# First attention layer: bias and minimum in one instruction a head, output projection as three products of rounded halves

### Which function is being tuned?

```
q = x @ W_q; k = context @ W_k; v = context @ W_v            # 16 heads of 64
scores = q k^T / 8 + bias * 2^-(head + 1)                    # bias: one 128 x 128 matrix
attn = softmax(scores)
out = (attn v, heads side by side) @ W_out + b_out           # 1024 -> 256
x = x + tanh(gate) * out
```

### What was edited?

In the first layer alone:

- The bias matrix is scaled for all 16 heads once, ahead of the first group (`sides`, 16 products on DVE). In `read_scores` one fused instruction a head adds the scaled bias, writes the sum and writes the minimum of each row; the separate reduction is gone. ACT's exponentials wait for these instructions themselves. The wait for the exponentials of two units ago moves ahead of the additions.
- `W_out` is loaded into one of the buffers of the raw weights (free when the v weights are split; SP waits for that), behind the rest of x, and split into `wo_hi` (ACT) and `wo_lo` (DVE).
- `evac_heads` writes a rounded `oT`, and a new step of DVE, `heads_lo`, subtracts it from `psV` and writes the rest to `o_lo`, once a step. `weigh_values` and `project_out` wait for this (`s_ol`) in place of `s_oT`.
- `project_out` makes three products of rounded halves for each chunk in place of one in float32.

```diff
+        raw_wo = qT[:, 1].rearrange("p h n -> p (h n)").rearrange("p (c n) -> p c n", c=HP) if first else wo
...
-            sp.dma_start(wo[:], d["L0_xattn_W_out" if first else "L1_xattn_Wo"].rearrange("(c p) n -> p c n", p=P)
-                         ).then_inc(s_late, 16)
...
                 sp.dma_start(t.x[:, 2 * GT:NB], d["x"][2 * GT:NB].rearrange("b p d -> p b d")).then_inc(t.s_rest, 16)
+            if first:
+                sp.wait_ge(s_w["v"], 18)
+                sp.dma_start(raw_wo, d["L0_xattn_W_out"].rearrange("(c p) n -> p c n", p=P)).then_inc(s_late, 16)
             sp.wait_ge(s_rwz, 1)
...
                     if first:
-                        act.wait_ge(s_min, at(g, UG, u + 1))
+                        act.wait_ge(s_read, at(g, UG, u + 1))
...
                 for j in range(8, NJ):
                     evac_job(0, 0, j)
+                if first:
+                    act.wait_ge(s_late, 32)
+                    a.activation(wo_hi[:], raw_wo, ACT.Copy).then_inc(s_wos, 1)
...
                     if first:
+                        if has(g, u, 2):
+                            ve.wait_ge(s_exp, at(g, UG, u - 1))
+                        settle(ve)
                         for h in range(HU):
                             odd, i = divmod(h, 2)
                             head = (u % UT) * HU + 2 * i + odd
-                            ins = v_.scalar_tensor_tensor(out=s[:, h], in0=t.side[:], scalar=-2.0 ** -(head + 1),
-                                                          in1=psS[:, odd, u % 2 * 2 + i], op0=ALU.mult, op1=ALU.add)
+                            ins = v_.tensor_tensor_reduce(out=s[:, h], in0=psS[:, odd, u % 2 * 2 + i], in1=sides[:, head],
+                                                          scale=1.0, scalar=3.0e38, op0=ALU.add, op1=ALU.min,
+                                                          accum_out=mn[:, u % 2, h:h + 1])
                         ins.then_inc(s_read, 1)
-                        if has(g, u, 2):
-                            ve.wait_ge(s_exp, at(g, UG, u - 1))
-                        ve.wait_ge(s_read, at(g, UG, u + 1))
-                        v_.tensor_reduce(mn[:, u % 2], s, AX, ALU.min).then_inc(s_min, 1)
...
+            def heads_lo(g, w):
+                u = 2 * w
+                if first and has(g, u, 4):
+                    half = (w - 2) % 2
+                    ve.wait_ge(s_oT, at(g, UG // 2, w - 1))
+                    v_.tensor_tensor(o_lo[:, half * 4:half * 4 + 4], psV[:], oT[:, half * 4:half * 4 + 4].bitcast(F32),
+                                     ALU.subtract).then_inc(s_ol, 1)
+
+            def w_out_lo():
+                ve.wait_ge(s_wos, 1)
+                v_.tensor_tensor(wo_lo[:], raw_wo, wo_hi[:].bitcast(F32), ALU.subtract).then_inc(s_wos, 1)
...
                 read_scores(g, 2 * w + 1)
+                heads_lo(g, w)
                 invert(g, 2 * w + 1)
...
                     split_in(0, x_hi, x_lo, s_xT)
+                    w_out_lo()
                     ve.wait_ge(t.s_rest, 16 * 6)
+                    for head in range(H):
+                        ins = v_.tensor_scalar(sides[:, head], t.side[:], -2.0 ** -(head + 1), None, ALU.mult)
+                    ins.then_inc(s_sides, 1)
+                    ve.wait_ge(s_sides, 1)
                     return
...
-                        pe.wait_ge(s_oT, at(g, UG // 2, u // 2 - 1))
+                        pe.wait_ge(s_ol if first else s_oT, at(g, UG // 2, u // 2 - 1))
...
-                    pe.wait_ge(s_oT, at(g, UG // 2, 4 * i // 2 + 2))
+                    pe.wait_ge(s_ol if first else s_oT, at(g, UG // 2, 4 * i // 2 + 2))
...
                     for c in range(HP):
-                        ins = mm(psM[:, 0], oT[:, c], wo[:, c], start=c == 0, stop=c == HP - 1)
+                        if first:
+                            ins = split_product(nc.tensor, psM[:, 0], oT[:, c], o_lo[:, c], wo_hi[:, c], wo_lo[:, c],
+                                                c == 0, c == HP - 1)
+                        else:
+                            ins = mm(psM[:, 0], oT[:, c], wo[:, c], start=c == 0, stop=c == HP - 1)
                     ins.then_inc(s_wo, 1)
```

More of the change, by code:

```diff
@@ L197, in attention @@
         w_lo = {w: m.sb(L + f"w{w}_lo", [P, DC, INNER], F32R) for w in "kvq"}
-        wo = m.sb(L + "wo", [P, HP, D])
+        if first:
+            wo_hi = m.sb(L + "wo_hi", [P, HP, D], F32R)
+            wo_lo = m.sb(L + "wo_lo", [P, HP, D], F32R)
+        else:
+            wo = m.sb(L + "wo", [P, HP, D])
         ctx = m.sb(L + "ctx", [P, GT, D])
@@ L212, in attention @@
         raw = {w: ap.rearrange("p (c n) -> p c n", c=DC) for w, ap in raw.items()}
+        raw_wo = qT[:, 1].rearrange("p h n -> p (h n)").rearrange("p (c n) -> p c n", c=HP) if first else wo
         S = m.sb(L + "S", [P, 4, HU, P])
         PT = m.sb(L + "PT", [P, 2, HU, P])
-        oT = m.sb(L + "oT", [P, HP, P])
+        oT = m.sb(L + "oT", [P, HP, P], F32R if first else F32)
+        if first:
+            o_lo = m.sb(L + "o_lo", [P, HP, P], F32R)
         stats = m.sb(L + "stats", [P, GT, 6])
@@ L251, in attention @@
         s_oT = sem(L + "heads_evacuated")
+        if first:
+            s_ol = sem(L + "heads_lo_made")
+            s_wos = sem(L + "w_out_split")
         s_wo = sem(L + "output_projected")
@@ L269, in attention @@
         else:
-            s_min = sem(L + "min_ready")
+            sides = m.sb(L + "sides", [P, H, P])
+            s_sides = sem(L + "sides_scaled")
         zeros = m.sb(L + "zeros", [P, 512])
@@ L408, in _ @@
                         sp.dma_start(t.affine[:, i, :], d[name].rearrange("(c p) -> p c", p=P)).then_inc(t.s_rest, 16)
-            sp.dma_start(wo[:], d["L0_xattn_W_out" if first else "L1_xattn_Wo"].rearrange("(c p) n -> p c n", p=P)
-                         ).then_inc(s_late, 16)
+            if not first:
+                sp.dma_start(wo[:], d["L1_xattn_Wo"].rearrange("(c p) n -> p c n", p=P)).then_inc(s_late, 16)
             if first:
                 sp.dma_start(t.x[:, 2 * GT:NB], d["x"][2 * GT:NB].rearrange("b p d -> p b d")).then_inc(t.s_rest, 16)
+            if first:
+                sp.wait_ge(s_w["v"], 18)
+                sp.dma_start(raw_wo, d["L0_xattn_W_out"].rearrange("(c p) n -> p c n", p=P)).then_inc(s_late, 16)
             sp.wait_ge(s_rwz, 1)
@@ L595, in evac_job @@
                     act.wait_ge(s_sc, at(g, WG, -WG))
+                if first and g == 1 and j == 8:
+                    act.wait_ge(s_wos, 2)
                 if begun(g, 2) and j == 4:
@@ L1130, in project_out @@
                         pe.wait_ge(s_late, 32)
+                        if first:
+                            pe.wait_ge(s_wos, 2)
                     for c in range(HP):
-                        ins = mm(psM[:, 0], oT[:, c], wo[:, c], start=c == 0, stop=c == HP - 1)
+                        if first:
+                            ins = split_product(nc.tensor, psM[:, 0], oT[:, c], o_lo[:, c], wo_hi[:, c], wo_lo[:, c],
+                                                c == 0, c == HP - 1)
+                        else:
+                            ins = mm(psM[:, 0], oT[:, c], wo[:, c], start=c == 0, stop=c == HP - 1)
                     ins.then_inc(s_wo, 1)
```

### Where does the old version spend its time?

How to read it: one execution, slowest core, us unless ns; L and a number is a source line. 1 busy time by engine, 2 the same in 40 slices (tenths; PEclk the granted TensorE clock), 3 DMA queues, 4 the chain that set the end, 5 groups by cost and what they waited for, 6 DMA issues and landing times. The chain is left out here.

```text
span 2069.0 us, 43982 instructions
## 1 busy us (share of the span) xinstructions
PE 1844.2 (89%) x14851; PEld 1661.0 (80%) x14851; DVE 1313.0 (63%) x3669; ACT 998.1 (48%) x2467; POOL 609.7 (29%) x730
## 2 busy tenths in 40 slices
PE   5999999999998399966999999999999379999991
PEld 5888888888886288855888888888887379999991
DVE  3677777787777333334887878777877345555545
ACT  3776766767766133324555455454455133333330
POOL 0013223223223300013334333434341254444420
PEclk9999999999999699987999999999999689999996
DMA  6688001001100299972222111111110142222106
GB/s 207 240 273 273 27 26 46 30 25 38 37 18 31 94 290 298 296 252 88 97 89 92 40 45 46 47 41 46 48 37 12 63 157 91 92 76 82 54 30 251
DMA packets 133982, 213.43 MB, mean 103 GB/s; under 512 B 16766, under 2 KB 84897, under 8 KB 133840
## 3 DMA queue, kind: packets, MB, share of 16 engines
q1 hardware_dynamic: 106448, 147.89, 21.4%
q0 software_dynamic: 23040, 59.58, 9.0%
q10 hardware_dynamic: 4352, 4.20, 0.6%
HBM read 111.88 MB, written 103.68 MB: 104 GB/s over the span
## 5 line engine op out<-in xcount | busy, mean ns | idle before, releaser
L486 POOL DMA_INDIRECT buf<-a_rxn,a_disp x192 | 199.9, 1041 | 254.4 <-DVE comb L871 90.5
L1132 PE MATMUL a_psM<-a_wo,a_oT 128*128 128x256 f32 x1024 | 234.1, 381 | 4.4 <-ACT a_oT L638 1.4
L617 ACT ACTIVATE a_S<-a_S,a_mn 128x128 f32<-128x128 f32 x512 | 198.9, 396 | 68.7 <-DVE a_mn L907 68.7
L1132 PEld LDWEIGHTS a_psM<-a_wo,a_oT 128*128 128x128 f32 x1024 | 191.5, 190 | 35.5 <-issue 3.4
L887 DVE TENSOR_TENSOR a_S<-a_S,a_rz 128x512 f32<-128x512 f32 x256 | 177.3, 693 | 8.8
L81 PE MATMUL e_psH<-e_x_hi,e_w_hi 128*128 128x256 f32 x640 | 182.5, 285 | 0.0
L82 PE MATMUL e_psH<-e_x_lo,e_w_hi 128*128 128x256 f32 x640 | 179.2, 280 | 0.0
L83 PE MATMUL e_psH<-e_x_hi,e_w_lo 128*128 128x256 f32 x640 | 179.2, 280 | 0.0
L81 PE MATMUL a_psP<-a_c_hi,a_wk_hi 128*128 128x256 f32 x512 | 155.7, 304 | 9.1 <-DVE a_c_lo L763 9.1
L81 PE MATMUL a_psP<-a_x_hi,a_wq_hi 128*128 128x256 f32 x512 | 156.9, 306 | 5.2 <-DVE a_x_lo L763 5.2
L1095 PE MATMUL a_psT<-ident,a_S 128*128 128x128 f32 x1024 | 139.3, 275 | 17.8 <-DVE a_S L887 17.8
(11 more groups left out here) (185 smaller groups left out, 4840.9 us busy)
## 6 DMA issues: line engine op xcount, KB each, us to landing
buf<-a_zeros SPq DMA_DIRECT2D x16, 1320.0 KB
buf<-a_zeros SPq DMA_DIRECT2D x16, 1024.0 KB
e_rows<-buf SPq DMA_DIRECT2D x64, 256.0 KB, 3.9
e_w_in<-in_L_ffn_w SPq DMA_DIRECT2D x64, 256.0 KB, 3.3
y<-e_y SPq DMA_DIRECT2D x64, 256.0 KB, 3.1
a_ctx<-in_ctx SPq DMA_DIRECT2D x32, 256.0 KB
e_w_out<-in_L_ffn_w SPq DMA_DIRECT2D x64, 128.0 KB, 3.8
y<-a_zeros SPq DMA_DIRECT2D x32, 256.0 KB, 2.3
```

Source lines behind the costliest of these rows:

```text
L486: g_.indirect_dma_start(out=buf, out_offset=bass.IndirectOffsetOnAxis(ap=disp[:, par, i, k:k + 1], axis=0), in_=rxn[:, par, i], in_offset= ...
L617: ins = a.activation(s[:, h], s[:, h], ACT.Exp, bias=mn[:, u % 2, h:h + 1], scale=-1.0, accum_out=z[:, u % 2, h:h + 1])
L1132: ins = mm(psM[:, 0], oT[:, c], wo[:, c], start=c == 0, stop=c == HP - 1)
```

### How long did it take before?

| | before |
|---|---|
| median of 3 runs | 2073.33 us (2072.45 to 2074.62) |
| the profiled execution | 2070.71 us; span from first to last instruction 2069.0 us |
| busy, whole span | PE 1844.2 us (89%), DVE 1313.0 (63%), ACT 998.1 (48%), POOL 609.7 (29%) |
| output projection, both layers | L1132: 1024 records on PE, 234.1 us |
| bias addition, first layer | L901: 512 on DVE, 111.8 us |
| minimum, first layer | L907: 128 on DVE, 87.8 us |
| ACT's wait for the minimum | L617: 68.7 us |

### Faster or slower?

Change in run time: -0.8%.

The changed kernel takes 2056.82 us (median, 2056.39 to 2058.12); the kernel before, taken with it, 2073.97 (2072.45 to 2075.82). The ratio is 0.992, with a 95% interval from 0.9908 to 0.9932: 17.1 us less. The forecast was 2056.4.

A forecast was written before the change was run, and what follows sets the result against it. PE bounds the first layer, DVE next. Start +4.3, group 0 -0.7, group 1 -1.3, groups 2 to 14 -18.5, tail -0.7: -16.9, giving 2056.4 us as median; own range 2047 to 2066, with rivals' near parts 2045 to 2078.

The forecast's parts named there:

- What bounds the kernel: First layer, 177 to 500 us: PE sets the pace, busy 319.60 of 323; DVE's stretch decides how much gain is kept.
- The output projection: PE, per tile: 24 rounded products at 0.12 make 2.88 us, saving 0.67 in step 1 and 0.77 in step 3.
- The price of a unit: DVE bias and minimum for four heads: 0.28 us a head, a (us per unit) = 1.12, 0.39 less than now.
- Rival A: DVE: minimum written within the fused instruction, 0.20 a head, a = 0.80 us per unit; 2045.4 us; chance 0.12.
- rivals B: DVE: accumulating costs what it does on ACT, 0.40 a head, a = 1.60 us per unit; 2086 us; chance 0.18.
- C: DVE: a head at 0.33 to 0.37 us, gain and loss cancel to within 0.2%; 2073 us; chance 0.14.
- cap: Most a group can gain, from PE's own terms: 0.67 + 0.77 + 0.21 + 0.42 = 2.07 us.
- the tail: End of the first layer, where DVE leads: eight shorter units, six low halves, two projections, together -0.7 us.
- Group 0: First group of the first layer: one output projection, -0.7 us.
- The low halves: DVE, once a step, 0.61 us: PE waits about 0.7 at step 2's weighing, none at the output projection.
- The start: Ahead of the first group: splitting output weights and scaling the side matrix on DVE, +4.3 us, bounds 3.5 and 5.1.
- rival D: Start: weight loads land after 46.5; 5 late would give 2061 us; within the forecast's spread, no separate chance.

The follow-up runs named there:

- the split alone: Changed kernel with the old DVE bias additions and separate minimum reduction put back, keeping the three-product output projection and low halves: 2092.16 us, ratio 1.0092 to the kernel before.
- a = 1.125: Changed kernel with one more DVE reduction, over 205 elements and never read, in each unit of 4 heads (a: us per unit): 2063.33 us, ratio 0.9953.
- 1.535: Changed kernel with one more DVE reduction, over 608 elements and never read, in each unit (us per unit): 2096.49 us, ratio 1.0112.
- the low halves in their better place: Low halves made ahead of a step's second unit, output weights also split early: changed kernel 2047.37 us; with the old bias and reduction 2082.95 us.

### Why was the prediction right, step by step?

**What bounds the kernel.** Right. PE is full in the first layer and DVE's stretch through steps 1 and 2 decides how much arrives; the split alone, with 61 us of "idle" DVE and a group 0.7 longer (0.4 without a jump), shows that it is this stretch and not the busy share. DVE's longest wait before, which the prediction doesn't name, doesn't change this. It lies in step 0, outside that stretch; between 180 and 560 it reads:

```profile
DVE a_rmx L806 <- PE a_psM L1175: 19.7, 9, 2.4
```

**The output projection.** The saving was put at 0.67 and 0.77 of a group; it is about 0.6 and 0.68, since a tile takes 2.97 (2.95 in step 1 of most groups), not 2.88. The 24 products do start every 0.12, but the weighing follows the last one only after 0.21.

**The price of a unit.** The term that was mis-sized: 0.28 a head, measured 0.21, a = 1.12 against 0.845. The mechanism was half right. The accumulator is written by an instruction of its own, as I expected, of 82 ns, the spacing of the short instructions that I took for nearest. But it starts at the same moment as the next fused instruction and adds 0.01 to the pitch, not 0.08. Rival A had the price, 0.20, though not the reason; rivals B (0.40) and C (0.33 to 0.37) fall with it. The copies of the side matrix came at 0.14 each instead of 0.20, 2.25 for the 16.

**Why the sum still held.** With a = 0.845 the prediction's own formula reaches its cap, 2.07 a group, and comes near rival A's 2045. Measured are 1.55 a group. The cap was too high: PE's own terms give 1.18 for the projections and 0.61 for the waits, and the low half keeps 0.23 of these: 1.56. Every second group has 0.2 more, from the longer wait of 0.42; the prediction took this wait, read in one group, for all of them. The three groups behind a jump lose about 0.4. So two errors of opposite sign met: the unit was cheaper, and PE had less to give back. The kernel with a = 1.125, the price the prediction had taken, shows the rest. It gains 8.8, not 16.9: a group gives 1.15, not 1.42, and the tail costs 4.0 where the sum had -0.7 (its terms add to -0.8; by the stages of that trace, 628.2 for group 15 and 665.8 for the last projection). The tail is the term that failed: the prediction counted only DVE's busy time there, while the low halves stand on the chain to the last projection. PE's waits for them in the tail of the changed kernel, 620.2 to 654.4:

```profile
PE a_psM L81 <- DVE a_o_lo L937: 4.6, 3, 1.6
PE a_psV L1145 <- DVE a_o_lo L937: 3.1, 3, 1.6
```

The shorter units, too, are worth less in the tail than the sum had them: with the fused instruction alone it is 2.0 shorter (31.5 against 33.5), where eight units of 0.66 would give 5.3. PE's timeline at the last projection, in the changed kernel and in the one before:

```profile
654.35 0.38 PE L81 MATMUL a_psM<-a_wo_hi,a_oT 128*128 128x256 f32 x1 [1.43 <-DVE a_o_lo L937]
```

```profile
672.23 3.72 PE L1132 MATMUL a_psM<-a_wo,a_oT 128*128 128x256 f32 x16 [0.70 <-ACT a_oT L638]
```

The 0.4 us by which the forecast missed the changed kernel is better than its terms deserve. Group 0 gave 2.0, not 0.7: PE isn't full in it (32.1 of 34 before), so the shorter units count there as well (with the fused instruction alone it is 1.0 shorter).

**The low halves.** Right in place and in kind between 177 and 500: a wait at step 2's weighing and none at the projection, 0.23 in most groups and 0.6 in three, where the prediction had 0.7 at its own price; at that price the trace shows 0.7 behind the jumps and 0.43 to 0.52 elsewhere. In the tail it was wrong: there PE waits for them at the projection too.

**The start.** Right: +4.2 for +4.3, with smaller copies and a later first norm as the errors. The loads were in time (upper half at 46.74 without a wait), so rival D falls.

**A rule that speaks against the change.** The Trainium skill, VectorE: DVE Perf Modes, Rules for kernel authors, advises against fusing and for few operations. Here eight instructions (four in the program) replace five and a unit is 0.66 shorter; the trace disagrees with the rule for passes of 128 to 512 elements, where the elements cost more than the instruction. The remark on the same page of the Trainium skill that an operation that writes out its accumulator counts as two instructions (Two Vector instructions with no wait between them) agrees with the trace, which shows both.

**Not foreseen.** The jump of DVE's loop. It cost the changed kernel about 0.4 for each of three groups, which puts the mean group (38.30) above those without a jump (38.2). What a gap of about 3 costs grows with the length of DVE's stretch: 0.1 with the fused instruction alone, 0.4 in the changed kernel, 0.7 at a = 1.125, 1.2 with the split alone and 1.8 at 1.535.

### What carries over to other kernels?

Price an edit on a second engine by the stretch in which the first engine waits for it, not by that engine's busy share: with the low halves in their better place the same split costs 10 us with the old unit and brings 12 with the new one. A sum that comes out right is no proof of its terms; put the assumed price into the kernel and time it. Work that is made once at the start belongs in the idle time of the engine, not where it was easy to write, and a loop's jump on an engine near the critical path should be looked for in the waits under "issue".

### What did the runs show of the hardware that I had not expected?

**An accumulator's read starts with the next instruction on DVE, and ahead of it on ACT.** On DVE the read of 82 ns starts with the next fused pass; the pitch of 128x128 fused passes is 0.21, of additions without an accumulator 0.20. On ACT the read of 194 ns starts 0.29 behind the start of its exponential, and the next exponential starts 0.09 into it: a pitch of 0.39. What the read costs ACT no run here separates. From ACT's timeline of the kernel before:

```profile
49.96 0.39 ACT L617 ACTIVATE a_S<-a_S,a_mn 128x128 f32<-128x128 f32 x1
50.25 0.19 ACT L617 ACTIVATION_READ_ACCUMULATOR a_S<-a_S,a_mn 128x1 f32 x1
50.34 0.39 ACT L617 ACTIVATE a_S<-a_S,a_mn 128x128 f32<-128x128 f32 x1
```

**A jump back costs DVE from 0.3 to 5.4.** In the first layer of the kernel before it was at most 0.4; in the second layer 2.9; in both layers of the changed kernel 3.0 and 2.6; 4.8 to 5.4 after the second loop had been moved by writing out the first, and 2.6 to 2.8 after moving it on by 64 instructions. Moving the first loop by 128 changed nothing. The Trainium skill, Runtime: NRT & Kernel Launch, Instruction fetch mechanics, says that a taken branch to an instruction outside the two blocks that are held has to wait for a fetch. The runs agree that the jump is the cause (no jump, no gap) and that the place of a loop matters (5.4 and 2.7 for the same instructions); which places cost what, and why the loop before paid only 0.4, they leave open.

**A long gap also costs the clock.** In the kernel with gaps of 4.8 to 5.4, the table of stages around the longest:

```profile
1188.00:1190.00 2.00, 0.35 (x4) 0.11 (x2) 0.18 (x1) 0.00 (x0) 1.70 (x2) 1.00 0.45 129
1190.00:1192.00 2.00, 0.00 (x0) 0.00 (x0) 1.93 (x5) 0.00 (x0) 0.01 (x1) 1.00 0.27 72
1192.00:1194.00 2.00, 1.78 (x11) 1.78 (x12) 1.84 (x6) 1.27 (x3) 0.00 (x0) 0.69 0.00 0
1194.00:1196.00 2.00, 2.00 (x11) 1.89 (x10) 1.26 (x3) 1.34 (x4) 0.00 (x0) 0.50 0.00 0
```

After 3.87 us without work PE comes back at a granted clock that falls to 0.50, the lower of its two levels (1.2 GHz), until about 1196. At the other two gaps of this kernel PE is without work for 3.4 and the clock falls to 0.50 too. With gaps of 2.6 PE is without work for 1.3 at the first of them, and the row from 1150 to 1300 of the changed kernel shows 1.00.
